# Latent attention on TensorE: two heads' score passes on row halves, unnormalised probabilities turned

### What does this kernel compute?

```python
q = (zn @ Wq).reshape(b, Nz, H, Dh).transpose(0, 2, 1, 3)
kv_in = jnp.concatenate([xn, zn], axis=1)            # 64 + 512 = 576 keys
k = (kv_in @ Wk).reshape(b, F, H, Dh).transpose(0, 2, 1, 3)
v = (kv_in @ Wv).reshape(b, F, H, Dh).transpose(0, 2, 1, 3)
sim = jnp.einsum('bhqd,bhfd->bhqf', q * scale, k)
alphas = jax.nn.softmax(sim, axis=-1)
out = jnp.einsum('bhqf,bhfd->bhqd', alphas, v)
out = out.transpose(0, 2, 1, 3).reshape(b, Nz, H * Dh)
return out @ Wout
```

### What was edited?

The queries of both heads of a pair lie in one tile, head 0 in rows 0 to 63 and head 1 in rows 64 to 127. A step is one block of 128 queries for both heads; their score matmuls alternate, each contracting over its own 64 rows, into the score bank of its head. Exponentials stay unscaled, are turned after each step into one bank per head (4 chunks each, and the context keys of both heads in one more), and ScalarE (even) and VectorE (odd) copy them out. Once a pair, the inverted sums are spread by GpSimd, turned by TensorE, and multiply the value sums as these leave PSUM. The value products of a pair are issued chunk by chunk in the steps of the next pair. The turns of the next batch's rows and its first two value projections have new places. The core of the diff:

```diff
@@ storage @@
-        q_hi = [sb(f"c_q_hi{e}", [P, CH, N], F32R) for e in range(2)]
-        k_hi = sb("c_k_hi", [P, CH, F], F32R)
+        q_hi, q_lo = sb("c_q_hi", [P, CH, N], F32R), sb("c_q_lo", [P, CH, N], F32R)
+        k_hi = sb("c_k_hi", [P, CH, S + F], F32R)
-        probs = [sb(f"c_probs{e}", [P, T, F]) for e in range(2)]
-        probs_t = [sb(f"c_probs_t{e}", [P, T + 1, N]) for e in range(2)]
+        probs = [sb(f"c_probs{i}", [P, 2 * F]) for i in range(2)]
+        probs_t = [sb(f"c_probs_t{i}", [P, 2 * T + 1, N]) for i in range(2)]
+        inv_t = [sb(f"c_inv_t{i}", [P, N]) for i in range(2)]
-        inv = sb("c_inv", [P, H * T])
+        inv, inv_wide = sb("c_inv", [P, H * T]), sb("c_inv_wide", [P, H * T, DH])
...
@@ GpSimd @@
+            def spread_inverse(j, c):
+                wait_apart(pool, inv_done.sem, inv_done.at(j, c + 1), passed.sem)
+                span = slice(2 * T * c, 2 * T * (c + 1))
+                pool.tensor_copy(inv_wide[:, span, :], inv[:, span].unsqueeze(2).to_broadcast([P, 2 * T, DH])) \
+                    .then_inc(inv_spread.sem, 1)
...
+                    for place in (slice(0, S), slice(S + N, S + F)):
+                        pool.tensor_copy(dst[:, :, place], src[:, :, bass.ds(j * S, S)]).then_inc(kctx_done.sem, 1)
...
@@ TensorE: scores, turns, value sums @@
-            def scores(j, hh, t):
-                k = T * hh + t
-                if k >= 2:
-                    pe.wait_ge(exp_done.sem, exp_done.at(j, k + 1 - 2))
-                c, e = hh // 2, hh % 2
-                cols = slice(t * P, (t + 1) * P)
+            def scores(j, s):
+                c, cols = s // T, slice(s % T * P, s % T * P + P)
-                    keys = slice(half * F // 2, (half + 1) * F // 2)
-                    last = three_pass(pe, score_v[k % 2][:, half, :], q_hi[e][:, c, cols], q_lo[e][:, c, cols],
-                                      k_hi[:, c, keys], k_lo[:, c, keys], True, True)
-                last.then_inc(score_done.sem, 1)
                 for half in range(2):
+                    for n, (q, k) in enumerate(((q_hi, k_lo), (q_lo, k_hi), (q_hi, k_hi))):
+                        for e in range(2):
+                            on = slice(64 * e, 64 * e + 64)
+                            if s > 0 and half == 0 and n == 0:
+                                pe.wait_ge(exp_done.sem, exp_done.at(j, 2 * (s - 1) + e + 1))
+                            last = pe.matmul(score_v[e][:, half, :], q[on, c, cols], k[on, c, head_keys(e, half)],
+                                             start=(n == 0), stop=(n == 2))
+                            if half == 1 and n == 2:
+                                last.then_inc(score_done.sem, 1)
+            def turn_head(j, s, e, after_rows):
+                bank, src, cols = turn_b[e], probs[s % 2], slice(s % T * P, s % T * P + P)
+                pe.wait_ge(exp_done.sem, exp_done.at(j, 2 * s + e + 1))
+                if s == 0:
+                    pe.wait_ge(f_lo.sem, f_lo.at(j, e + 1 - 2))
+                elif e == 1:
+                    pe.wait_ge(odd_taken.sem, odd_taken.at(j, s))
+                elif after_rows is not None:
+                    pe.wait_ge(proj_act.sem, proj_act.at(j + 1, after_rows + 1))
+                elif s % T == 0:
+                    pe.wait_ge(inv_taken.sem, inv_taken.at(j, s // T))
+                else:
+                    pe.wait_ge(even_taken.sem, even_taken.at(j, s))
+                for fc in range(T):
+                    first = e * (F + S) + fc * P
+                    last = pe.transpose(bank[:, fc * P:(fc + 1) * P], src[:, first:first + P], ident[:, :])
+                last.then_inc((odd_turned if e else even_turned).sem, 1)
...
+                last = pe.transpose(sum_b[1][:, s % T * P:s % T * P + P], probs[s % 2][:, N:N + 2 * S], ident[:, :])
...
+            def turn_inverse(j, c):
+                pe.wait_ge(inv_spread.sem, inv_spread.at(j, c + 1))
+                pe.wait_ge(even_taken.sem, even_taken.at(j, T * c + T))
                 for t in range(T):
+                    k = 2 * (T * c + t)
+                    last = pe.transpose(turn_b[0][:, t * P:(t + 1) * P],
+                                        inv_wide[:, k:k + 2, :].rearrange("p e d -> p (e d)"), ident[:, :])
+                last.then_inc(inv_turned.sem, 1)
...
+                for fc in chunks:
+                    ...
                     for e in range(2):
+                        on = slice(64 * e, 64 * e + 64)
+                        if fc < T:
+                            v, p = v_rows[:, fc, 2 * c * DH + 64 * e:2 * c * DH + 64 * e + 64], probs_t[c % 2][:, T * e + fc, :]
+                        else:
+                            v, p = v_ctx[on, c, :], probs_t[c % 2][on, 2 * T, :]
+                        last = pe.matmul(sum_b[0][on, :], v, p, start=(fc == 0), stop=(fc == T))
...
+                for s in range(STEPS + 1):
+                    if s < STEPS:
+                        scores(j, s)
+                    if s > 0:
+                        r = s - 2 - FIRST_ROWS_TURN
+                        turn_head(j, s - 1, 0, r if more and r in range(C) else None)
+                        turn_head(j, s - 1, 1, None)
+                        turn_context(j, s - 1)
+                    if s > T:
+                        c, part = (s - 1) // T - 1, (s - 1) % T
+                        weigh_values(j, c, (part,) if part < T - 1 else (part, T))
+                    if s > 0 and s % T == 0:
+                        turn_inverse(j, s // T - 1)
+                    if more and s - 1 - FIRST_ROWS_TURN in range(C):
+                        r = s - 1 - FIRST_ROWS_TURN
+                        pe.wait_ge(even_taken.sem, even_taken.at(j, s))
+                        turn_rows(j + 1, r, turn_b[0])
+                if more:
+                    project(j + 1, 2, 3)
+                weigh_values(j, CH - 1, range(T + 1))
...
@@ ScalarE @@
+            def take_even(j, s):
+                act.wait_ge(even_turned.sem, even_turned.at(j, s + 1))
+                act.activation(probs_t[s // T % 2][:, 0:T, s % T * P:s % T * P + P],
+                               turn_b[0][:, :].rearrange("p (a n) -> p a n", a=T), ACT.Copy).then_inc(even_taken.sem, 1)
+            def take_inverse(j, c):
+                act.wait_ge(inv_turned.sem, inv_turned.at(j, c + 1))
+                act.activation(inv_t[c % 2][:, :], turn_b[0][:, :], ACT.Copy).then_inc(inv_taken.sem, 1)
+                for s in range(STEPS + 1):
+                    if s < STEPS:
+                        for e in range(2):
+                            k = 2 * s + e
+                            act.activation(probs[s % 2][:, head_probs(e)].rearrange("p (a n) -> p a n", a=2), score_v[e], ACT.Exp,
+                                           bias=nmax[:, k:k + 1], accum_out=sums[:, k:k + 1]).then_inc(exp_done.sem, 1)
+                    if s > 0:
+                        take_even(j, s - 1)
+                    if s > 0 and s % T == 0:
+                        take_inverse(j, s // T - 1)
+                    if more and s - 1 - FIRST_ROWS_TURN in range(C):
+                        take_rows(j + 1, s - 1 - FIRST_ROWS_TURN, turn_b[0])
+                    if more and s - 1 - FIRST_ROWS_TURN == C:
+                        take_rows(j + 1, C)
...
@@ VectorE @@
-                        for e in range(2):
-                            on = slice(64 * e, 64 * e + 64)
-                            last = dve.scalar_tensor_tensor(q_lo[e][on, u - 6, :], o[on, :], SCALE,
-                                                            q_hi[e][on, u - 6, :].bitcast(F32), ALU.mult, ALU.subtract)
+                        last = dve.scalar_tensor_tensor(q_lo[:, u - 6, :], o, SCALE, q_hi[:, u - 6, :].bitcast(F32),
+                                                        ALU.mult, ALU.subtract)
...
-            def invert(j, k):
-
-                dve.wait_ge(exp_done.sem, exp_done.at(j, k + 1))
-                dve.reciprocal(inv[:, k:k + 1], sums[:, k:k + 1]).then_inc(inv_done.sem, 1)
-                dve.wait_ge(inv_done.sem, inv_done.at(j, k + 1))
-                p = probs[k // T % 2][:, k % T, :]
-                dve.tensor_scalar(p, p, inv[:, k:k + 1], None, ALU.mult).then_inc(norm_done.sem, 1)
+            def invert(j, c):
+                dve.wait_ge(exp_done.sem, exp_done.at(j, 2 * T * (c + 1)))
+                span = slice(2 * T * c, 2 * T * (c + 1))
+                dve.reciprocal(inv[:, span], sums[:, span]).then_inc(inv_done.sem, 1)
+            def take_odd(j, s):
+                dve.wait_ge(odd_turned.sem, odd_turned.at(j, s + 1))
+                dve.tensor_copy(probs_t[s // T % 2][:, T:2 * T, s % T * P:s % T * P + P],
+                                turn_b[1][:, :].rearrange("p (a n) -> p a n", a=T)).then_inc(odd_taken.sem, 1)
+            def take_context(j, c):
+                dve.wait_ge(ctx_turned.sem, ctx_turned.at(j, c + 1))
```

(157 more changed lines are left out.)

106 lines of the change are left out of this document (20 added, 86 removed).

### What did one profiled run look like?

The page is one execution under the profiler, slowest core; times in us unless marked ns, Lnnn a source line. Parts: engine busy times, 40 slices in busy tenths (PEclk is TensorE's granted clock), DMA queues, the critical chain, the costliest instruction groups (busy, mean ns, idle before and its releaser), DMA issues. The chain is left out here.

```text
span 2377.1 us, 46371 instructions
## 1 busy us (share of the span) xinstructions
PE 2057.1 (87%) x16902; PEld 1708.1 (72%) x16902; DVE 1833.2 (77%) x5404; ACT 758.2 (32%) x1437; POOL 405.0 (17%) x438
## 2 busy tenths in 40 slices
PE   5658689888988898889888998688898998989887
PEld 3547488787878797879787887466666766666675
DVE  5755988898889888988898886586866868686684
ACT  4434021112111211122012210454545545454552
POOL 3322321212121212121212120200000000000000
PEclk9878799999999999999999999799999999999998
DMA  5540000000000000000000000200000000000000
GB/s 159 172 169 10 1 15 14 9 11 7 13 13 7 7 13 13 7 7 13 13 7 7 13 9 7 75 1 27 0 26 0 26 0 26 26 0 26 0 18 9
DMA packets 51154, 58.10 MB, mean 24 GB/s; under 512 B 4000, under 2 KB 46240, under 8 KB 51104
## 3 DMA queue, kind: packets, MB, share of 16 engines
q1 hardware_dynamic: 48928, 53.23, 7.1%
q10 hardware_dynamic: 2176, 4.19, 0.5%
HBM read 40.64 MB, written 16.78 MB: 24 GB/s over the span
## 5 line engine op out<-in xcount | busy, mean ns | idle before, releaser
L731 PE MATMUL b_bank<-key_up,key_rows 128*128 128x256 f32 x2048 | 449.0, 380 | 8.2 <-DVE key_rows L942 8.2
L731 PEld LDWEIGHTS b_bank<-key_up,key_rows 128*128 128x128 f32 x2048 | 387.7, 190 | 70.4 <-DVE key_rows L942 12.0
L722 PE MATMUL b_bank<-b_weigh_v,b_hot_u 128*128 128x64 bf16 x6144 | 223.0, 205 | 100.3 <-DVE key_rows L942 100.3
L722 PEld LDWEIGHTS b_bank<-b_weigh_v,b_hot_u 128*128 128x128 bf16 x6144 | 220.4, 106 | 104.3 <-issue 101.8
L55 PE MATMUL b_bank<-b_x_hi,b_key_lo 128*128 128x256 f32 x1024 | 292.5, 286 | 0.3 <-ACT key_rows L802 0.3
L56 PE MATMUL b_bank<-b_x_lo,b_key_hi 128*128 128x256 f32 x1024 | 285.9, 279 | 0.0
L57 PE MATMUL b_bank<-b_x_hi,b_key_hi 128*128 128x256 f32 x1024 | 285.6, 279 | 0.0
L802 ACT ACTIVATE key_rows<-b_bank 128x512 f32<-128x512 f32 x256 | 153.0, 598 | 290.1 <-PE b_bank L57 290.1
L930 DVE TENSOR_TENSOR b_weigh_v<-b_hot_v,b_part 64x1024 bf16<-64x1024 bf16 x384 | 243.5, 687 | 0.9
L1451 ACT ACTIVATE c_probs<-c_score,c_nmax 128x576 f32<-128x576 f32 x256 | 188.8, 739 | 166.4 <-DVE c_nmax L1563 162.1
L797 ACT ACTIVATE b_expo<-b_delta 128x64 f32<-128x64 f32 x32 | 8.2, 256 | 715.0 <-DVE b_coords L864 715.0
(11 more groups left out here) (224 smaller groups left out, 3777.8 us busy)
## 6 DMA issues: line engine op xcount, KB each, us to landing
a_xa<-in_x_dram SPq DMA_DIRECT2D x8, 512.0 KB, 3.7
a_xr<-in_x_dram SPq DMA_DIRECT2D x8, 512.0 KB, 4.6
key_rows<-in_L_ffn_key_in_dram SPq DMA_DIRECT2D x8, 512.0 KB, 4.8
key_up<-in_L_ffn_key_out_dram SPq DMA_DIRECT2D x8, 512.0 KB, 5.8
x_rows<-a_x SPq DMA_DIRECT2D x8, 512.0 KB, 3.5
x_norm_t<-a_xt ACTq DMA_DIRECT2D x8, 512.0 KB, 2.8
b_x_raw<-x_norm_t SPq DMA_DIRECT2D x16, 256.0 KB, 2.7
b_x_rows<-x_rows SPq DMA_DIRECT2D x16, 256.0 KB, 2.7
```

The lines of the kernel that those rows point to most:

```text
L722: last = pe.matmul(w_b[q % 4][:, mm * 64:(mm + 1) * 64], hot_u[h][:, m, :], weigh_v[h][:, k, m, :, :].rearrange("p r v -> p (r v)"), start ...
L731: last = pe.matmul(up_b[:, 0:D], gated[:, v, t * P:(t + 1) * P], key_up[:, v, :], start=(v == 0), stop=(v == NV - 1))
```

### How fast was the old version?

| | |
|---|---|
| time, median of 3 runs | 2377.64 us (2376.55 to 2379.75) |
| the profiled execution: its own time, its span | 2378.84 us, 2377.1 us |
| granted TensorE clock, mean | 0.951 of full speed |
| busy: TensorE, VectorE, ScalarE, GpSimd | 87%, 77%, 32%, 17% |
| busy TensorE weight loads | 72% |
| score matmuls L55, L56, L57 into `c_score` of 288 columns | 167.7, 151.2, 150.5 us busy, 512 each |
| low parts of the queries, VectorE L1531 | 64 of 689 ns, 44.1 us |
| scaling of probabilities, VectorE L1543 | 256 of 521 ns, 133.3 us |

### Did it help?

Run time went down by 2.3%.

| | before | after |
|---|---|---|
| time, median | 2377.1 us (4 runs) | 2323.35 us (4 runs, 2321.45 to 2323.83) |
| ratio | | 0.9771, 95% interval 0.9754 to 0.9788 |
| span of the profiled execution | 2377.1 us | 2321.9 us |
| busy TensorE, VectorE, ScalarE | 2057, 1833, 758 us | 2023, 1690, 700 us |
| the fifth batch, first maximum to first maximum | 104.06 us | 97.83 us |

The kernel is 54 us faster. The two profiled executions differ by 55.2 us: 1.9 us lie ahead of VectorE's reduction of `c_x` in the set-up of the third stage (it starts at 1497.61 us before and at 1495.67 after; why is open), 5.6 us between there and the first maximum of the first batch (1548.70 and 1541.19 us), and 47.7 us in the batches behind it.

What follows compares the result with a forecast made beforehand. TensorE was taken to bound the heads, 72.4 us a batch; steps and exposed terms of about 68.5 would save 3.9 a batch, 31 for eight, perhaps 3 more from low parts: 2343 us, 2305 to 2420 in 8 of 10 cases.

Steps and rivals of the forecast that it cites:

- The heads are bound by TensorE.: Third stage, a batch's heads: TensorE was taken as the limit, some 72.4 us for 32 score tiles.
- It pays only if the two row halves run at the same time.: Score matmuls: with overlap of the 64-row halves, twelve take what six take now, 1.05 us.
- slow case: Score matmuls: without overlap of row halves or weight loads, scores take 1.84 us, steps 4.3, the kernel ends near 2445.
- A step of 3.5 us: Step chain: scores 1.05, two maxima 0.75, second exponential 0.74, its sum about 0.1, hand-overs 0.1 us.
- the 56 of the sum: A batch's heads: sixteen steps of 3.5 us each make 56 us.
- The exposed terms: Work outside the step chains: turns 6.5 us, next batch's layer norm on VectorE 3.5, last step's tail 3.5.
- five turns at 1.3 us: Exposed in a batch: three turns of the inverses and two of the next rows, 6.5 us with one hidden.
- the tail of the last step: End of a batch's heads: 3.5 us exposed after the last step.
- The sum: A batch's heads: steps and exposed terms, about 68.5 us against 72.4, 3.9 us less a batch.
- the hidden turn: One of the five exposed turns, 1.3 us each, expected to hide behind the layer norm.
- the queries' low parts: Halved work on the queries' low parts, expected to give perhaps 3 us more.

### Why was the prediction right, and where it failed?

The forecast was faster, 2343 us, between 2305 and 2420. The change took 2323.35 us against 2377.1 before: right in direction, with 35 us of gain forecast where 54 came.

**The main cause of the outcome.** The gain comes from what the new step leaves out and where it puts the value products, and not from the overlap of the two heads' scores. With the row halves given up (128 rows in each score matmul) and the two heads' scores issued one after the other, no two score matmuls overlap as row halves, and the kernel took 2323.6 us, the same as the change. On the way from the kernel before to that run the parts can be read from runs whose stage had a granted clock of 0.98 to 0.99. Counted from the first maximum of the stage to the end, so that what lies ahead does not blur them:

- The kernel before takes 828.4 us. Without VectorE's scaling of the probabilities (133 us of its work) in the old order it takes 807.7: 20.7 us less.
- The new order of steps with the value products still in a block takes 808.7 us: nothing more. Its time is 5.5 us lower (2352.9 against 2358.4), but this lies ahead of the first maximum, where GpSimd's zero fills are gone.
- With the value products spread over the steps it is 780.3 us: 28.4 less, the largest part. The chunks lie in time in which TensorE waits.

The change itself takes 780.7 us. Ahead of the first maximum it gains 5.6 us once in the stage's set-up, nearly all of it where VectorE no longer works beside GpSimd's zero fills, and 1.9 us before that. The parts depend on one another, so this is one path of several: in the new order the scaling is worth more, 2355.2 us with it and 2323.6 without.

**"The heads are bound by TensorE."** This opened the forecast, and held in part only. In the batch read before, TensorE was busy for 61.8 of the 71.4 us up to the last value product, and taking work off VectorE alone gave 20 us.

**"It pays only if the two row halves run at the same time."** As the reason for the gain, this is the step that failed. That they would do so was right: twelve score matmuls end 1.07 us after the first start, as six did before, and a pair takes 0.29 us, as one did. The Trainium skill, "TensorE: Matmul & The Clock Gate", section "Part 3: Packing small matmuls — row/col tiling", says that matmuls on different row groups run concurrently. This trace agrees, for two halves of 64 rows in float32r. For the kernel as built the condition held too: alternated as in the change, but over 128 rows, it took 2389 us and lost against the kernel before. But that order creates the need that the overlap then meets: head 0's second matmul stands behind head 1's first, which waits for the second exponential. The forecast's slow case, 2445 us, was still too slow, as the next maximum came 1.6 us after the second exponential's release, where it had 1.84 us of scores on the chain of each step. With the heads one after the other, head 0's scores lie beside the second exponential, and a step without a value chunk takes 2.77 us without any overlap in the array, against 3.37 in the change.

**A step of 3.5 us.** The forecast made a step of scores, two maxima, one exponential and hand-overs. Measured were 3.37: the second maximum and exponential follow the first at 0.71 to 0.73 us. Sixteen steps make 2.1 us less than the 56 of the sum. The value chunk did fit beside the chain, with nothing to spare: it ends as the next scores begin.

**The exposed terms.** Beside the steps the forecast had five turns at 1.3 us, one of them hidden, and 3.5 us for the next batch's layer norm, 8.7 us in all. In the batch read, the two turns of the next rows cost 1.2 to 1.3 us each, two of the turns of the inverses 1.35 and 1.5, the one that coincides with the norm 2.5, the norm's other steps 0.4, and a step at the lowered clock 0.4: 8.6 us. What then remains for the tail of the last step is 4.4 us, against 3.5.

**The sum.** The printed terms add up to 68.2 us with the hidden turn taken off (69.5 with it), where 68.5 was used. Measured were 66.9 us from the first scores to the last pair's value product, without the moved projections: 2.1 less in the steps, 0.9 more in the tail. Before it was 72.5 (71.4, and 1.1 ahead of the first maximum), so this batch gained 5.6 us in its heads, where 3.9 was forecast, and 0.6 in its second part. Over the stage a batch gained 5.8 us on average and the last one 7.1, 47.7 us in all, where the forecast had 31 and 3 for the queries' low parts. The term that was mis-sized is that of the sixteen steps, and the 5.6 us of the fills and the 1.9 us ahead of the stage were in no term.

### What carries over to other kernels?

When two engines hand tiles back and forth, first look at what the in-order program puts behind a wait. Interleaving two streams on one engine ties the early one to the late one's release, and an overlap in the array may then only win back what the interleaving cost. So try the plain order beside the packed one. Before either, take work that no one waits for, cut it into pieces as long as the engine's wait in a step, and put one piece into each wait: here this was the largest part of the gain. And when a gain is split into parts by runs, compare the time in the loop apart from the time ahead of it.

### What did the runs show of the hardware?

A matmul of half the rows does not cost less by itself. In the run with 64 rows and the heads one after the other, starts on one half follow at 0.13 us, as with 128 rows.

Four VectorE scalings of 128x256 took 5.28 us while GpSimd filled tiles with zeros, and 1.38 us in the kernel without the fills; one of 128x512 took 1.61 and 0.49 us. The product that ran between them took 0.75 us in both.

With the row halves in use the granted clock fell at the start of six of the eight batches. Windows of the first steps of a batch, of the change and then of the run with 128 rows and the heads one after the other (the column before the DMA share is the granted clock):

```profile
1935.47:1938.84 3.37, 1.39 (x12) 1.04 (x12) 1.41 (x2) 1.55 (x4) 0.00 (x0) 0.96 0.76 241
1938.84:1942.30 3.46, 3.46 (x21) 2.96 (x21) 2.11 (x3) 2.04 (x5) 0.00 (x0) 0.54 0.66 220
```

```profile
2031.56:2034.30 2.74, 1.82 (x14) 1.58 (x13) 1.51 (x3) 1.63 (x4) 0.00 (x0) 1.00 0.63 203
2034.30:2037.10 2.80, 2.80 (x23) 2.62 (x23) 2.21 (x3) 1.98 (x5) 0.00 (x0) 1.00 0.93 311
```

In the change TensorE was busy for 1.39 of 3.37 us and the clock was at 0.54, near the lower of its two levels (1.2 GHz), through the next 3.46 us: eight turns took 1.97 us instead of 1.09. In the other run it was busy for 1.82 of 2.74 us, and the clock stayed at 1.00 in all eight batches. The Trainium skill, "TensorE: Matmul & The Clock Gate", section "Part 1: The HAM clock gate (the "warmup" mystery)", ties the granted clock to how busy TensorE has been. The two runs fit that. The batches of the change do so only in part: in the fourth and the sixth TensorE was as little busy in these steps (1.40 of 3.40 us), and the clock stayed at 1.00. Each of their first two steps took 3.37 us, where the first three batches took 4.01 and 4.08 us. Without these falls the change would be about 6 us faster than measured, by an estimate from its batches (98.2 us on average, 97.4 to 97.5 in those two). The stage's mean was 0.97 in the change, 0.99 with 128 rows, and 0.93 where the scaling was put back into the alternated order. There the loss was 55 us, and 32 us where the clock held. That the rest of it is the clock's is likely by these rows, and was not isolated.
